# The row sums of the softmax shift on VectorE, in one instruction per tile, with ScalarE's and GpSimd's later work reordered

### What is the reference?

```python
x = x + fake_quant(layernorm(x)) @ fake_quant(ctx)              # block 0, attention part
x = x + ffn0(layernorm(x))                                      # weight, LoRA experts with a router
# block 1, attention part
t = layernorm(x)
Q = t @ Wq + bq
K = ctx @ Wk + bk
x = x + softmax(Q @ K.T / sqrt(512)) @ ctx
# block 1, last layer
t = layernorm(x)
x = x + t @ W.T + bias + sum_e coeff_e * scale_e * (t @ A_e.T) @ Bf_e.T
```

### Which lines change?

VectorE forms product and row sum of a tile with one `scalar_tensor_tensor` that has an `accum_out`, behind the first batch's q low parts and ahead of the second's. GpSimd's products and ScalarE's sums are gone. On GpSimd the context subtractions of the first batch come first, then the four of `weff`, then the context of the second batch. On ScalarE the copies of the first batch's context and all four of `weff` stand ahead of the second q eviction, the second batch's context behind it. The last normalisation waits for the sum, which is now the only reader of y in the shift.

```diff
-            def shift_products(t):
-
-                pool.wait_ge(S["y_ready"], NT + t + 1)
-                if t >= 1:
-                    pool.wait_ge(S["shift_sum"], t)
-                nc.gpsimd.tensor_tensor(prod[:], y[t][:], u_bc[:], ALU.mult).then_inc(S["shift_prod"], 1)
-
...
             cT_low(4)
-            shift_products(0)
             weff_sum(0)
             inverse_root(LN3 + TPB, TPB)
-            shift_products(1)
             cT_low(5)
-            shift_products(2)
             weff_sum(1)
-            shift_products(3)
             cT_low(6)
+            weff_sum(2)
             cT_low(7)
-            weff_sum(2)
             weff_sum(3)
-            for i in range(2, BATCH * CT):
+            for i in range(2, CT):
                 ctx_low(i)
             for m in range(KT):
                 weff_low(m)
+            for i in range(CT, BATCH * CT):
+                ctx_low(i)
...
                 if ln == LN4:
-                    act.wait_ge(S["shift_prod"], t + 1)
+                    act.wait_ge(S["shift_sum"], t + 1)
...
-            def shift(t):
-                act.wait_ge(S["shift_prod"], t + 1)
-                nc.scalar.activation(prod[:], prod[:], ACT.Identity, accum_out=sm[:, 0, t:t + 1])\
-                    .then_inc(S["shift_sum"], 1)
...
             q_evac(0)
-            shift(0)
-            shift(1)
-            shift(2)
-            shift(3)
+            for i in range(2, CT):
+                ctx_high(i)
+            for m in range(KT):
+                weff_high(m)
             q_evac(1)
-            for i in range(2, BATCH * CT):
+            for i in range(CT, BATCH * CT):
                 ctx_high(i)
             softmax(0)
-            weff_high(0)
-            weff_high(1)
             softmax(1)
             p_evac(0)
-            weff_high(2)
-            weff_high(3)
...
+            def shift(t):
+
+                dve.wait_ge(S["u_sb"], 1)
+                dve.wait_ge(S["y_ready"], NT + t + 1)
+                if t:
+                    dve.wait_ge(S["shift_sum"], t)
+                stt(prod[:], y[t][:], 1.0, u_bc[:], ALU.mult, ALU.mult, accum_out=sm[:, 0, t:t + 1])\
+                    .then_inc(S["shift_sum"], 1)
+
...
             q_low(0)
+            for t in range(NT):
+                shift(t)
+            dve.wait_ge(S["c_ready"], 1)
             dve.wait_ge(S["shift_sum"], NT)
-            dve.wait_ge(S["c_ready"], 1)
             own.mark(ts(sm[:, 0, :], sm[:, 0, :], cvec[:, KT:KT + 1], None, ALU.add))
             q_low(1)
```

More of the change, by code:

```diff
@@ L210, in two_blocks @@
         names = """d_vecs d_la d_wT d_lb d_w1T d_a d_b d_bias d_out
-            id_ready rstd_ready bkbc vq_ready cq_ready la_lo wT_lo eb_ready ctx_lo cT_lo weff_lo shift_prod resb_ready
+            id_ready rstd_ready bkbc vq_ready cq_ready la_lo wT_lo eb_ready ctx_lo cT_lo weff_lo resb_ready
             wqk_hi x_u ctx_u m_hi u_sb aqT_ready la_hi wT_hi ctx_hi cT_hi yT_hi tmp_sb hr_ready gex_ready
```

### Where does the old version spend its time?

How to read it: one execution, slowest core, us unless ns; L and a number is a source line. 1 busy time by engine, 2 the same in 40 slices (tenths; PEclk the granted TensorE clock), 3 DMA queues, 4 the chain that set the end, 5 groups by cost and what they waited for, 6 DMA issues and landing times.

```text
span 115.2 us, 1846 instructions
## 1 busy us (share of the span) xinstructions
PE 107.2 (93%) x647; PEld 87.8 (76%) x649; DVE 69.7 (60%) x209; ACT 65.4 (57%) x123; POOL 78.8 (68%) x79
## 2 busy tenths in 40 slices
PE   5899896798989999999999999999999997999990
PEld 5777683387948899777868999987788884888890
DVE  0259859994489745376898155009445917985431
ACT  4443799099973586294676574339984406344200
POOL 4197579908896883999959205999999993666000
PEclk9999999999999999999999999999999999999999
DMA  2889999998930000200000000000000000000242
GB/s 81 253 282 352 424 411 423 398 421 299 404 128 6 3 0 11 80 0 0 6 0 0 0 0 3 6 0 3 0 0 0 0 0 0 0 6 0 91 182 91
DMA packets 4185, 12.57 MB, mean 109 GB/s; under 512 B 592, under 2 KB 848, under 8 KB 3664
## 3 DMA queue, kind: packets, MB, share of 16 engines
q1 hardware_dynamic: 4176, 12.45, 28.5%
HBM read 11.40 MB, written 1.05 MB: 108 GB/s over the span
## 4 chain that ended last, share of the span: by engine, by line
POOL 32%; PE 31%; ACT 10%; DVE 8%; DMA 7%; issue 5%; SPq 4%; DVEq 0%; POOLq 0%; ACTq 0%
POOL ctx_l L343 9%; POOL cT_l L343 7%; DMA ctx<-in_ctx 7%; PE bank L963 6%; PE bank L965 5%; PE bank L964 5%; ACT cu L459 4%; POOL weff_l L343 3%; POOL prod L371 3%; PE bank L1041 3%; POOL weff L361 3%; ACT xu L453 2%; SPq L260 2%; POOL rstd L319 2%; PE bank L1124 2%
## 5 line engine op out<-in xcount | busy, mean ns | idle before, releaser
L319 POOL TENSOR_TENSOR rstd<-ve,mhalf 128x1 f32<-128x1 f32 (+2 forms) x12 | 9.2, 768 | 13.5 <-DVE ve L691 10.1
L478 ACT ACTIVATE y<-res,nb,rstd 128x512 f32<-128x512 f32 x12 | 9.5, 813 | 11.2 <-DVE nb L746 11.2
L751 DVE TENSOR_TENSOR yT_l<-bank,yT_h 128x512 fp32r<-128x512 f32 x12 | 8.0, 686 | 10.7 <-ACT yT_h L496 10.6
L343 POOL TENSOR_TENSOR cT_l<-cT,cT_h 128x512 fp32r<-128x512 f32 x8 | 10.2, 1291 | 0.0
L343 POOL TENSOR_TENSOR ctx_l<-ctx,ctx_h 128x512 fp32r<-128x512 f32 x8 | 10.1, 1322 | 0.0
L371 POOL TENSOR_TENSOR prod<-y,u_bc 128x512 f32<-128x512 f32 x4 | 5.2, 1292 | 6.5 <-ACT prod L521 6.5
L496 ACT CAST yT_h<-bank 128x512 fp32r<-128x512 f32 x12 | 6.7, 587 | 4.7 <-PE bank L1041 4.7
L677 DVE BATCH_NORM_STATS2 st<-res 128x6 f32<-128x512 f32 x12 | 8.1, 686 | 0.1
L1124 PE MATMUL bank<-yT_h,m_h 128*128 128x256 f32 x32 | 8.1, 288 | 0.0
L1125 PE MATMUL bank<-yT_h,m_l 128*128 128x256 f32 x32 | 8.0, 283 | 0.0
L1041 PE MATMUL bank<-ident,y 128*128 128x128 f32 x48 | 7.1, 277 | 0.7 <-ACT y L478 0.5
(11 more groups left out here) (181 smaller groups left out, 336.8 us busy)
## 6 DMA issues: line engine op xcount, KB each, us to landing
ctx<-in_ctx SPq DMA_DIRECT2D x4, 512.0 KB, 9.0
cT<-in_ctxT SPq DMA_DIRECT2D x2, 1024.0 KB, 7.2
wq<-in_wq SPq DMA_DIRECT2D x4, 256.0 KB, 5.9
wk<-in_wk SPq DMA_DIRECT2D x4, 256.0 KB, 6.2
x<-in_x SPq DMA_DIRECT2D x2, 512.0 KB, 7.8
wT<-in_wT SPq DMA_DIRECT2D x1, 1024.0 KB, 12.3
w1T<-in_w1T SPq DMA_DIRECT2D x1, 1024.0 KB, 17.0
out<-res SPq DMA_DIRECT2D x3, 256.0 KB, 2.0
```

The costliest lines, as they stand in the source:

```text
L319: nc.gpsimd.tensor_tensor(rstd[:, i:i + n], ve[:, i:i + n], mhalf[:, 0:n], ALU.pow)\
L343: nc.gpsimd.tensor_tensor(lo, raw, hi.bitcast(F32), ALU.subtract).then_inc(S[lo_sem], 1)
L478: nc.scalar.activation(y[t][:], res[:, t, :], ACT.Identity, bias=nb[:, YT[ln] + t:YT[ln] + t + 1], scale=rstd[:, ln + t:ln + t + 1]).then_ ...
L751: tt(yT_l[:, :, t, :], bank[t][:].rearrange("p (k t) -> p k t", k=KT), yT_h[:, :, t, :].bitcast(F32), ALU.subtract).then_inc(S["yT_lo"], 1)
```

### What were the times without the change?

| what | value |
|---|---|
| median of three | 117.2 us (117.02 to 117.68) |
| the profiled execution | 117.06 us, its span 115.2 us |
| busy: TensorE matmul, VectorE, ScalarE, GpSimd | 107.2, 69.7, 65.4, 78.8 us |
| granted TensorE clock over the span | 1.00 |
| first score product of the second batch (third of four) starts | 80.01 us |
| normalised tile 0 of the last layer on ScalarE, then probability eviction 3 | 95.06, then 95.78 us |
| transposes of the last layer's tile 1, then its first matmul | 99.98, then 100.34 us |

### What was expected?

The prediction took TensorE to bound the stretch from about 58 us, with one stop before attention tile 3. Removing it gave 117.2 - 1.1 = 116.1 us, range 115.7 to 116.8; everything else freed lay off TensorE's path.

### Did it help?

Run time went down by 1.1%.

The changed kernel takes 116.11 us (median; 115.89 to 116.28) against 117.39 us for the kernel before (117.02 to 117.68) in the same runs. The ratio is 0.9892, with a 95% interval of 0.987 to 0.9913: 1.1% faster. The profiled execution has a span of 114.2 us, at a granted TensorE clock of 0.998.

The account below looks back on a forecast made before the run.

Parts of the forecast that it names:

- The cause of the gain: On GpSimd, the last normalisation's tile 0 root waits behind four weff subtractions until 94.18 us; its variance is there at 91.87.
- The size of the step on TensorE: Attention tile 3 starts at 96.02 us instead of 97.13, behind transposes of 0.36 us: 1.11 us gained.
- the length of the new instruction: On VectorE, four new instructions take 0.75 us each, the nearest form's time: 3.0 us, from 70.64 to 73.7.
- q low parts at 76.5 us: On VectorE, the second batch's q low parts end near 76.5 us instead of 79.9.
- the 84 us of the forecast: GpSimd, without four products of 1.29 us each and the gaps between them, should be idle by about 84 us.
- the 80 us at which TensorE took up the product: On TensorE, the third score product starts at 80 us, against which the end of the q low parts was set.
- a slower outcome: Accumulating form at 2.5 us: q low parts near 82.4, TensorE loses 2.6 and gains 1.1 us, 118.7 us; slower 0.04.
- The rhythm behind attention tile 3: On TensorE, the matmuls behind attention tile 3 keep their 3.2 us rhythm, with some 0.1 us to spare.

### Why the time fell as forecast, though the new instruction took twice its forecast length

**The cause of the gain was read rightly.** The prediction said that attention tile 3 would start 1.11 us earlier on TensorE and that the time would be 116.1 us. TensorE runs its queue almost back to back from 58 us. Apart from 0.2 us at 60.5 us, which both kernels have, the profile shows one wait before the change: attention tile 3 started at 97.13 us, where its slot was at 96.02. The stop came from GpSimd, where the reciprocal root of the last normalisation's tile 0 stood behind four weff subtractions until 94.18, though its variance was there at 91.87. ScalarE's normalised tile and, behind it in the same queue, the eviction of probability tile 3 waited with it. After the change the root starts at 91.59 and attention tile 3 at 96.05, 1.08 us earlier; the last output tile's instruction is 1.09 us earlier; the time went from 117.39 to 116.11 us (ratio 0.9892, interval 0.987 to 0.9913). The size of the step on TensorE holds. That the time itself was met to 0.01 us is luck in part: the prediction started from 117.2 us, the kernel before measured 117.39 in these runs and 117.17 in later ones, and the drop of 1.28 us between the medians is 0.2 us more than the trace shows.

**The main cause is shown from both sides.** With nothing changed in the old kernel but that root put ahead of two of the subtractions, so that it ran right behind its variance, the kernel took 116.16 us against 117.17 (ratio 0.9911), with all products and sums still on GpSimd and ScalarE. With the whole change in place but the root held behind two subtractions, until 93.90 us, it took 116.82 us (ratio 0.9983, interval 0.9964 to 1.0003). Almost all that the change pays comes from GpSimd being idle when that variance arrives. Of the 2.6 us that the root came earlier, TensorE could use 1.1; the rest lay behind its own queue.

**Work taken away elsewhere gave nothing measurable.** GpSimd lost 3.7 us and ScalarE 2.2 us of busy time, and the queues were reordered. With the sums on VectorE and both queues in their old order the kernel took 115.95 us (ratio 0.9903, interval 0.9876 to 0.993), not measurably different from the whole change. There the second batch's q low parts were ready at 76.32 us instead of 79.97, and in the traces that gave TensorE 0.16 us, less than the spread of the runs, since its queue reaches the product that waits for them only at 79.98 us.

**The term that was wrong: the length of the new instruction.** The prediction took 0.75 us, from a VectorE instruction of the same kind with one input in PSUM, so 3.0 us for the four, and q low parts at 76.5 us with over 3 us to spare. Measured were 1.54 us each, 6.6 us from the first start to the last end, and q low parts at 79.97 us. The product that waits for them started at 80.02, its slot was at 79.98: nothing was to spare. The step that failed is the choice of the row: it priced the instruction alone, and it was to run beside a busy GpSimd. In the kernel with the old queue order, three of the four sums fell where GpSimd was idle; those took 0.69 us, and the first, beside a weff addition of GpSimd, 1.48 us. So neither accumulation nor two inputs in SBUF doubles it by itself. ScalarE does not either: it worked beside one of the sums of 0.69 us and stood idle during part of one of 1.55 us. GpSimd pays too: these are GpSimd instructions of the changed kernel, each in a window of its own, beside the sums and then behind them:

```profile
71.52 1.75 POOL L343 TENSOR_TENSOR ctx_l<-ctx,ctx_h 128x512 fp32r<-128x512 f32 x1
73.24 1.73 POOL L343 TENSOR_TENSOR ctx_l<-ctx,ctx_h 128x512 fp32r<-128x512 f32 x1
74.93 1.74 POOL L343 TENSOR_TENSOR weff_l<-weff,weff_h 128x512 fp32r<-128x512 f32 x1
...
78.34 2.54 POOL L343 TENSOR_TENSOR weff_l<-weff,weff_h 128x512 fp32r<-128x512 f32 x2
```

They take 1.74 us beside the sums and 1.27 us behind them. That is why GpSimd was done at 85.88 us and not by the 84 us of the forecast: four of its instructions were 0.47 us longer, 1.9 us in all, which the wait of 5.71 us before the root took up. The two engines take turns: the first sum starts at 70.62 in the middle of a GpSimd instruction that ends at 71.57, and ends itself at 72.12, 0.55 us later; the GpSimd instruction that starts at 71.52 is 0.5 us longer than one alone. The Trainium skill, in SBUF — State Buffer, section "Who interferes with whom", says that a VectorE instruction with two SBUF inputs contends with a GpSimd instruction that reads SBUF; this case's traces agree, with 1.54 against 0.69 us on VectorE and 1.74 against 1.27 us on GpSimd. The Trainium skill, in Vector Engine (DVE) Microarchitecture Reference, section "Points that are easy to get wrong", says that this kind of instruction (there `S2S2D2_STT`) with two non-bf16 SBUF sources runs at half throughput. This case does not bear that out: with both sources f32 in SBUF and GpSimd idle it took 0.69 us, the time of VectorE's other passes over 512 elements here, and the measurement decides.

**Why the wrong term did no harm.** The four sums fell into a wait of VectorE's own, 6.92 us long, and took almost all of it, so that the q low parts ended at 79.97 us where they had ended at 79.95 before. That the two fit was luck; the prediction had not worked it out. It had also read the 80 us at which TensorE took up the product as a limit that stood by itself, while that start was already set by the q low parts, 0.06 us behind their end. One more sum in the changed kernel made TensorE wait 1.58 us for the q low parts and took 117.76 us (ratio 1.0042). The prediction had named a slower outcome, 118.7 us if the instruction took 2.5 us, and gave slower a chance of 0.04. It was closer than that: at 1.54 us the slack was used up, and further time on VectorE goes into the kernel's time, as the fifth sum shows. The chance rested on a slack that was not there.

**The rhythm behind attention tile 3** was forecast to hold: the matmuls behind it were to keep their distances, with 0.1 us to spare. They did, and more was spare: the normalised tile 1 runs on ScalarE from 97.80 to 98.62 us and its transposes start on TensorE at 98.91, right behind the matmul at 98.68, so 0.29 us lie between.

### What carries over to other kernels?

When TensorE is saturated, look for its few stops and follow each to the one instruction that stood too late in some queue; its place, and not the work around it, is what the change is worth, and moving it alone may give all of it. Price a moved VectorE instruction with both inputs in SBUF by what GpSimd does at that time: here it doubled, and GpSimd's own instructions grew by a third. A gain that comes out as forecast does not vouch for the terms off the path; compare them as well, since here one had used up all the slack.

### What did the runs show of the hardware?

- One `scalar_tensor_tensor` of 128x512 f32, both inputs in SBUF, with `accum_out`: 0.69 us, and 0.08 us for the accumulator's read, when GpSimd is idle; 1.48 to 1.56 us beside GpSimd's tensor_tensor stream.
- The small addition on the sums (128x4, a few bytes per partition) took 0.23 us with GpSimd idle, and 0.49 us in the kernel before and 1.07 us in the changed kernel with GpSimd busy: this tiny VectorE instruction took up to 0.84 us more beside GpSimd instructions of about 1.3 us. The q low parts, which read one input from PSUM, took 1.65 us for four in both cases, so they were not touched.
